# Order of work around the norms, the x-row store and the weight splits in a one-core vision tower

## The diff under test

- The two loads of the position rows are issued ahead of patches 7 to 9. The rows' names (`output_rows`) and the statistics of patches 4 to 6 are computed by DVE in front of the first norm, no longer after the third; ACT's roots and tap weights are put at other tiles to match.
- POOL makes the low halves of the first tap's weights earlier, and its first strip between those of the second and third. It takes chunk 3 behind strip 8.
- ACT's splits are placed elsewhere: during the projections at tiles 4, 5, 6; during the convolutions at 1, 3, 5, 9; none ahead of the first output copy; the copies for the experts (`copy_xa`) no longer stand behind a split; 15 chunks instead of 13 are left for the shared tiles, one per half tile.
- The x rows are stored behind the load of chunk 17 instead of chunk 11.
- The last norm's scaling moves from DVE to ACT, and half of `low_x`'s second write is replaced by zeros.
- The gate's square root comes behind shared tile 0; the router skips tile 0, and its counting and naming come one tile later.

```diff
-HIGH_SHARED = (2, 2, 2, 2, 2, 2, 1, 0, 0, 0)
+HIGH_SHARED = 15
-COUNT_AT, NAME_AT = 3, 7
+COUNT_AT, NAME_AT = 4, 8
 # SyncE
+            for q in range(2):
+                sp.dma_start(pos_sb[:, q, :, :]..., spots[q]...).then_inc(s_pos, 16)
             for t in range(KEPT, TILES):
                 ...
                 load_patches(t)
-            for q in range(2):
-                sp.dma_start(pos_sb[:, q, :, :]..., spots[q]...).then_inc(s_pos, 16)
-            for c in range(RING, 12):
+            for c in range(RING, 18):
                 load_chunk(sp, c)
             ...
             store_tokens(sp, x_places, xr_words, 0, TILES, s_rows)
-            for c in range(12, NX * CHUNKS):
+            for c in range(18, NX * CHUNKS):
                 load_chunk(sp, c)
 # POOL
+            tap_lows(0)
             pool.wait_ge(taps_ps, 2)
             ...
-            for k in range(3):
-                ...
+            tap_lows(1)
+            build_strip(0)
+            tap_lows(2)
             ...
                 build_strip(n)
+                if n == STRIPS:
+                    split_low(CHUNKS)
 # ACT
-                if t in (4, 6, 8):
+                if t in (4, 5, 6):
                     split_high(1)
             ...
-                if n >= STRIPS:
+                if n in (1, 3, 5, 9):
                     split_high(1)
             ...
             def high_x(k):
+                act.wait_ge(nb_ready, k + 1)
+                for t in range(t0, t1):
+                    act.activation(tok1(t), h_tok[:, t, :], ACT.Identity, scale=rstd[:, t:t + 1], bias=nbias[:, t:t + 1]).then_inc(n_ready, 1)
             ...
             act.wait_ge(vr_ready, 2 * NG + 2)
-            split_high(1)
             copy_o(0)
             ...
             high_x(2)
-            split_high(1)
             for t in range(0, TILES, 2):
                 copy_xa(t)
-            split_high(1)
+            act.activation(warm, eps[:, 0:1], ACT.Exp)
+            split_high(NX * CHUNKS - HIGH_SHARED - done[0])
             ...
-            act.wait_ge(gate_softplus, 1)
-            act.activation(gs[:, 5, :], gs[:, 4, :], ACT.Sqrt).then_inc(gate_root, 1)
             for s in range(TILES):
                 ...
                 high(s, 0)
+                if 2 * s < HIGH_SHARED:
+                    split_high(1)
                 silu(s, 1)
                 ...
                 high(s, 1)
-                split_high(HIGH_SHARED[s])
+                if s == 0:
+                    act.wait_ge(gate_softplus, 1)
+                    act.activation(gs[:, 5, :], gs[:, 4, :], ACT.Sqrt).then_inc(gate_root, 1)
+                if 2 * s + 1 < HIGH_SHARED:
+                    split_high(1)
 # DVE
-            for t in (4, 5):
-                patch_stats(t)
+            dve.wait_ge(s_front, NFRONT)
+            output_rows()
+            for t in (4, 5, 6):
+                patch_stats(t)
             first_norm(0)
-            patch_stats(6)
+            patch_stats(7)
             second_norm(0)
-            patch_stats(7)
-            third_norm(0)
             for t in (8, 9):
                 patch_stats(t)
-            dve.wait_ge(s_front, NFRONT)
-            output_rows()
+            third_norm(0)
             first_norm(1)
             ...
-            def fourth_norm(k):
+            def fourth_root(k):
                 root(3, k)
-                normalize(h_tile, 3, k)
+                dve.scalar_tensor_tensor(out=nbias[:, t0:t1], in0=mv[:, t0:t1, 0], scalar=-1.0, in1=rstd[:, t0:t1], op0=ALU.mult, op1=ALU.mult).then_inc(nb_ready, 1)
             ...
             def router(s, hh):
-                next(choosing if ...)
+                if s > 0:
+                    next(choosing if ...)
```

More of the change, by code:

```diff
@@ L78 @@
 SEQUENCE = ((1, 0), (2, 0), (1, 1), (2, 1), (1, 2), (2, 2), (3, 0), (3, 1), (3, 2))
-ROOTS = ((0, 0), (1, 0), (2, 0), (0, 1), (0, 2), (1, 1), (2, 1), (1, 2), (2, 2), (3, 0), (3, 1), (3, 2))
+ROOTS = ((0, 0), (1, 0), (0, 1), (2, 0), (0, 2), (1, 1), (2, 1), (1, 2), (2, 2), (3, 0), (3, 1), (3, 2))
 X_BANKS = (0, 5)
@@ L178, in build @@
         gr = sb("gr", [P, 4, TILES])
+        nbias = gs[:, 13, 2 * NROWS:2 * NROWS + TILES]
+        warm = gs[:, 13, 2 * NROWS + TILES:2 * NROWS + TILES + 1]
         chan_cols = gs[:, 13, 0:2 * NROWS].rearrange("p (j r) -> p j r", j=2)
@@ L278, in build @@
         y_rows = nc.dram_tensor("y_rows", [ROWS + P, D], F32).ap()
-        (rows_turned, rows_copied, s_small, s_rest, s_front, s_id, s_chan, s_wlin, s_pos, s_beta, beta_clear, cols_set, taps_ps, u_normed, s_out, ones_set,
+        (rows_turned, rows_copied, s_small, s_rest, s_front, s_id, s_chan, s_wlin, s_pos, s_beta, beta_clear, cols_set, taps_ps, u_normed, nb_ready, s_out, ones_set,
          dve_c, act_c, pool_c, wg_ready, win_exp, hw_ready, habs_ready, hsum_ready, xf_turned,
@@ L293, in build @@
          h_turned, ha_copied, hb_copied, down_done, y_copied, s_base, id16_set) = (sem(name) for name in """
-            rows_turned rows_copied s_small s_rest s_front s_id s_chan s_wlin s_pos s_beta beta_clear cols_set taps_ps u_normed s_out ones_set dve_c act_c pool_c wg_ready win_exp hw_ready
+            rows_turned rows_copied s_small s_rest s_front s_id s_chan s_wlin s_pos s_beta beta_clear cols_set taps_ps u_normed nb_ready s_out ones_set dve_c act_c pool_c wg_ready win_exp hw_ready
             habs_ready hsum_ready xf_turned xf_copied shift_ps shift_set wc_ready where_ready
@@ L404, in _ @@
                 sp.dma_start(dst, src).then_inc(s_front, 16)
+            for q in range(2):
+                sp.dma_start(pos_sb[:, q, :, :].rearrange("p j n -> p (j n)"), spots[q].to_broadcast([P // 2, 2, TH * D])).then_inc(s_pos, 16)
             for t in range(KEPT, TILES):
@@ L409, in _ @@
                 load_patches(t)
-            for q in range(2):
-                sp.dma_start(pos_sb[:, q, :, :].rearrange("p j n -> p (j n)"), spots[q].to_broadcast([P // 2, 2, TH * D])).then_inc(s_pos, 16)
             for c in range(RING):
                 load_chunk(sp, c)
-            for c in range(RING, 12):
+            for c in range(RING, 18):
                 load_chunk(sp, c)
@@ L488, in _, with tap_lows @@
             pool.wait_ge(pos_ready, 1)
+            def tap_lows(k):
+                pool.wait_ge(tap_high, 2 * k + 2)
+                pool.tensor_tensor(w_taps[:, k, 1, :], lin[k][0].rearrange("p a n -> p (a n)"), w_taps[:, k, 0, :], ALU.subtract).then_inc(tap_low, 1)
+                pool.wait_ge(tap_low, 2 * k + 1)
+                pool.tensor_tensor(w_taps[64:P, k, 2, :], lin[k][1][64:P, :, :].rearrange("p a n -> p (a n)"), w_taps[64:P, k, 2, :], ALU.subtract).then_inc(tap_low, 1)
+                pool.wait_ge(tap_low, 2 * k + 2)
+                pool.wait_ge(beta_high, 2 * k + 2)
+                pool.tensor_tensor(w_taps[96:97, k, 3, :], beta[96:97, 2 - k, :, :].rearrange("p a n -> p (a n)"), w_taps[96:97, k, 3, :], ALU.subtract).then_inc(beta_low, 1)
+                pool.wait_ge(beta_low, k + 1)
+            tap_lows(0)
             pool.wait_ge(taps_ps, 2)
@@ L538, in split_low @@
                 pool.wait_ge(lo_split, c + 1)
-            for n in range(STRIPS - 1):
+            for n in range(1, STRIPS - 1):
                 build_strip(n)
@@ L549, in _ @@
                 build_strip(n)
-            for c in range(CHUNKS, NX * CHUNKS - 2):
+                if n == STRIPS:
+                    split_low(CHUNKS)
+            for c in range(CHUNKS + 1, NX * CHUNKS - 2):
                 split_low(c)
@@ L673, in _ @@
                 copy_patches(t)
-                if t == 3:
-                    tap_weights(0)
+                if t in (3, 5, 7):
+                    tap_weights((t - 3) // 2)
                 if t == 4:
+                    sqrt(0, 0)
                     copy_taps()
[L678 to L683, removed]
+                if t == 6:
+                    sqrt(1, 0)
+                if t == 7:
+                    sqrt(0, 1)
+                if t == 8:
+                    sqrt(2, 0)
+            sqrt(0, 2)
             high_u(0)
@@ L766, in _ @@
             copy_o(6)
+            copy_o(8)
             sqrt(3, 0)
-            copy_o(8)
             copy_o(9)
-            split_high(1)
             high_x(0)
@@ L874, in root @@
                 link(dve.reciprocal(rstd[:, t0:t1], std[:, t0:t1]))
[L876 to L880, removed]
             def h_tile(t):
@@ L1030, in _ @@
                 if t == TILES - 1:
+                    low_v(t - 1)
                     dve.wait_ge(proj_done, t + 1)
@@ L1034, in _ @@
                     largest_x(t)
-                    low_v(t - 1)
                     low_v(t)
@@ L1057, in _ @@
             link(dve.memset(vr[:, :, 3 * P + DT:ROW], 0.0))
+            link(dve.memset(xr[:, :, 3 * P + DT:ROW], 0.0))
             def finish(n):
@@ L1096, in add_o @@
                 norm_stats(h_tile, k)
-            def fourth_norm(k):
+            def fourth_root(k):
```

(15 more changed lines are left out.)

## What the kernel has to compute

```python
out = layernorm(p, ln1_g, ln1_b); out = einsum('bnp,pe->bne', out, W) + b
out = layernorm(out, ln2_g, ln2_b); h = concat([cls, out]) + pos_embed
u = _layernorm(h)
z = conv3(u @ W_lin.T + b_lin);  v = z[2D:] + u.T;  xs = z[:D], z[D:2D]
for i in range(2):
    v = v + softmax(xs[i], axis=1) * _fft_conv(h_filt[i], v, Bmat[i])
h = h + v.T + v.T @ W_out.T + b_out
f = _layernorm(h)
scores = sqrt(softplus(f @ gate_w)); indices = top_k(scores + gate_bias, 2)
y = silu(min(f @ w1s, 10)) * clip(f @ w3s, -10, 10) @ w2s
routed = sum over the chosen experts of weight * expert(f)
h = h + y + routed
```

## Where the time went without the edit

| | |
|---|---|
| median of three runs | 456.55 us (456.51 to 456.94) |
| the profiled execution, its span | 458.25 us, 456.4 us |
| busy: PE, weight loads | 75%, 58% |
| busy: DVE, ACT, POOL | 66%, 48%, 52% |
| mean granted TensorE clock | 0.916 of full speed |
| chain that ended last | PE 43%, DVE 20%, ACT 8% |

### Profiler output for the unedited kernel

The page is one execution under the profiler, slowest core; times in us unless marked ns, Lnnn a source line. Parts: engine busy times, 40 slices in busy tenths (PEclk is TensorE's granted clock), DMA queues, the critical chain, the costliest instruction groups (busy, mean ns, idle before and its releaser), DMA issues.

```text
span 456.4 us, 9107 instructions
## 1 busy us (share of the span) xinstructions
PE 342.6 (75%) x3056; PEld 263.3 (58%) x3057; DVE 303.4 (66%) x679; ACT 220.5 (48%) x427; POOL 236.1 (52%) x185
## 2 busy tenths in 40 slices
PE   4997419879699171066676679999989998999881
PEld 3887407657599161054444457777766776776660
DVE  2656997757668457057979987766666665666660
ACT  1368105476434464176456534555545445554440
POOL 3528999943397847053565652044444343444321
PEclk9999958979899786577899999999999999999997
DMA  8774000002400660951546401332222222222214
GB/s 273 228 220 94 0 0 1 1 1 69 123 1 1 190 172 19 244 165 40 160 141 190 121 1 36 81 55 42 42 30 36 39 42 42 40 31 38 35 16 97
DMA packets 24809, 36.04 MB, mean 79 GB/s; under 512 B 3970, under 2 KB 17268, under 8 KB 24756
## 3 DMA queue, kind: packets, MB, share of 16 engines
q1 hardware_dynamic: 18448, 28.46, 22.0%
q0 software_dynamic: 4992, 5.97, 8.5%
q10 hardware_dynamic: 1332, 1.12, 0.8%
HBM read 30.84 MB, written 5.59 MB: 80 GB/s over the span
## 4 chain that ended last, share of the span: by engine, by line
PE 43%; DVE 20%; ACT 8%; issue 4%; DMA 3%; SPq 1%; POOL 1%; POOLq 0%; DVEq 0%; ACTq 0%
PE ps L1355 35%; PE ps L1580 5%; DVE front L1289 2%; DVE ps L1283 2%; ACT slots L604 2%; DMA stage<-in_w 2%; DVE ps L1276 2%; ACT front L793 1%; PE ps L1563 1%; SPq L387 1%; DVE stat L866 1%; DMA y_rows<-front,y_at 1%; DVE ps L879 1%; POOL slots L537 1%; POOL slots L536 1%
## 5 line engine op out<-in xcount | busy, mean ns | idle before, releaser
L1355 PE MATMUL ps<-slots,front 128*128 (+1 forms) x1168 | 153.4, 283 | 7.6 <-DVE front L1289 3.6
L1355 PEld LDWEIGHTS ps<-slots,front 128*128 128x128 f16 x1168 | 101.7, 98 | 38.5 <-issue 10.4
L563 POOL DMA_INDIRECT y_rows<-front,y_at x26 | 41.2, 1585 | 83.0 <-DVE front L1305 80.3
L787 ACT ACTIVATE front<-ps 128x384 f32<-128x384 f32 x72 | 35.2, 489 | 63.6 <-PE ps L1355 63.6
L537 POOL TENSOR_TENSOR slots<-stage,slots 128x768 f16<-128x768 f32 (+1 forms) x27 | 52.1, 1930 | 20.9 <-ACT slots L606 19.1
L1289 DVE TENSOR_TENSOR front<-ps,front 128x384 f16<-128x384 f32 x72 | 40.1, 557 | 33.9 <-ACT front L793 33.6
L364 POOL TENSOR_TENSOR slots<-diag,h 128x1280 f16<-128x1280 f16 x24 | 55.9, 2331 | 6.4 <-PE ps L1355 4.6
L793 ACT ACTIVATE front<-ps 128x384 f16<-128x384 f32 x72 | 35.3, 490 | 48.6 <-DVE ps L1283 48.5
L1580 PE MATMUL ps<-id,front 128*128 128x128 f16 x432 | 36.3, 220 | 27.4 <-DVE front L1289 23.7
L536 POOL TENSOR_TENSOR slots<-stage,slots 64x768 f16<-64x768 f32 x18 | 29.9, 1659 | 52.1 <-ACT slots L604 51.7
L1355 PE MATMUL ps<-slots 128*128 128x192 f32 (+10 forms) x480 | 50.3, 266 | 3.7 <-issue 3.7
(11 more groups left out here) (243 smaller groups left out, 450.2 us busy)
## 6 DMA issues: line engine op xcount, KB each, us to landing
stage<-in_w SPq DMA_DIRECT2D x18, 384.0 KB, 3.6
stage<-in_w SPq DMA_DIRECT2D x36, 192.0 KB, 4.3
stage<-in_w SPq DMA_DIRECT2D x9, 576.0 KB, 4.9
slots<-in_xtok SPq DMA_DIRECT2D x10, 384.0 KB, 6.6
front<-in_pos SPq DMA_DIRECT2D x2, 480.0 KB, 5.6
out<-y_rows SPq DMA_DIRECT2D x1, 888.0 KB, 4.7
x_rows<-front SPq DMA_DIRECT2D x6, 144.0 KB, 2.7
y_rows<-h_tok SPq DMA_DIRECT2D x8, 108.0 KB, 2.4
```

The costliest lines, as they stand in the source:

```text
L563: pool.indirect_dma_start(y_rows, bass.IndirectOffsetOnAxis(y_at[:, i:i + 1], 0), ybuf[:, i % 2, :], None, compute_op=ALU.add).then_inc(s_ ...
L787: act.activation(sg[:, hh, :], ps[:, hh, 0:HI], ACT.Silu).then_inc(silu_done, 1)
L1355: return pe.matmul(o, lhsT, rhs, start=first, stop=last, skip_group_check=True)
```

## Timing with the edit

Run time went down by 5.0%.

The changed kernel takes 435.43 us (median of four executions: 431.43, 435.39, 435.47, and one of 1201.22 that nothing explains and that is left out of the ratio; without it the median is 435.39), and the kernel before, run beside it, 456.75 us (456.51 to 457.56): the ratio is 0.9501, with a 95% interval of 0.9436 to 0.9566. The forecast was 431 us, between 423 and 441.

The account below looks back on a forecast made before the run. Routed tiles from about 275 us were taken as PE-bound and untouched; ahead of them, one chain through the stages sets the end. Terms 8 + 5 + 2 + 13 - 3 = 25 us gave 431 us, range 423 to 441.

Parts of the forecast that it names:

- The front: Before the projections: row numbers moved into DVE's 7.85 us idle time before the first norm leave the chain; 8 us won.
- The output projection: PE idled 5.84 us for ACT's copy behind a split awaiting its chunk; putting that split behind three copies wins 5 us.
- The last norm: Ten normalizations take DVE about 4 us; ACT must do them in the same chain, between splits; 2 us won.
- The store: PE's 16.70 us idle, from x rows issued before chunk 12's load, shrinks to some 3 us of copies; 13 us won.
- The shared tiles: Two more splits, one more router tile, two further table loads and the store in the weight stream: 3 us lost.
- The rival: Shared tiles become bound by the weight stream, ACT waiting for each chunk; about 460 us; chance of slower 0.04.

## Review

### Why the prediction was right, and what in it was wrong

The kernel became 21.3 us faster (456.75 to 435.43 us) mainly because the stages ahead of the last norm's end became shorter, and not because of the gap that was closed behind them. With that gap put back (the normed rows stored early and ACT's weight splits ahead of its copies, both as before, with 14 chunks left for the shared tiles instead of 15), the changed kernel still took 435.26 us: in that trace the gate's matmuls ended 17.5 us earlier than in the kernel before, and the ten shared tiles were 4.8 us shorter. With everything ahead of the convolutions put back alone it took 441.65 us, so 6.2 us are shown to be the front's; the rest is read from the traces and was not undone alone.

The forecast of 431 us, 423 to 441, held; its sum was 25 us. In the changed kernel's own trace the gate's matmuls end 30.35 us earlier (168.49 instead of 198.84 us), the shared tiles behind them give 7.6 us back (91.0 us instead of 83.5), and the routed tiles stay as they were. That the sum came so close was in part luck. It credited 13 us to the gap, which won nothing. Against that, the gate came 17.5 us earlier without the gap where the other three terms made 15, and the shared tiles were then 4.8 us shorter where 3 us of loss had been forecast.

**The front** was forecast at 8 us, from moving the row numbers into DVE's idle time before the first norm. With the whole front put back as before, the changed kernel took 441.65 us, 6.2 more; with the row numbers alone put back, 438.64, 3.2 more. The two profiles show more, 11.55 us at the start of the convolutions, but the profiled execution before starts them latest of the four kernels profiled with the old front (115.35 to 119.74 us). The direction and the reason were right: DVE's row numbers, 8.6 us beside POOL's strips, became 2.56 us beside short POOL operations, at a place where DVE had idled, and PE started the projections at 55.45 instead of 66.25. Only part of these 10.8 us reached the end: with the row numbers alone put back, PE started 5.55 us later and the convolutions 2.0 us later.

**The output projection** (5 us, from a copy that stood behind a split that waited for its chunk) came out so in the trace: the first output projection gained 5.1 us over the transposes ahead of it. **The last norm** (2 us) did so only by the choice of its start: from DVE's first add to the last write it fell from 16.2 to 14.2 us, but 1.6 us were lost just ahead of that add, and from the first output projection to the last write only 0.35 us were won. Neither was undone alone, so that their share of the end was not shown.

**The store** was forecast at 13 us, from a gap of 16.70 us in PE ahead of the gate that would shrink to about 3. As a wait it was read correctly: the stretch from the norm's last write to the gate fell from 17.5 to 4.5 us, 13.0 us. As a gain it was credited wrongly. The gap could be closed by storing the normed rows later in the weight stream or by putting ACT's copies ahead of its weight splits; either alone made the kernel before 11.7 or 13.6 us faster. In the changed kernel, with both undone, the gap was back (17.76 us of idle PE, the gate 12.9 us later) and the time was 435.26 us, the same. The shared tiles then took 78.7 us instead of 91.0: the splits that ACT and POOL did in the gap no longer ran beside DVE, whose same 142 instructions took 66.1 us instead of 75.4. The kernels agree with this reading, though none changed POOL's work alone: the store moved alone in the kernel before left POOL's 25 instructions in the shared tiles as they were, and there nearly the whole gap was won. A part of the gap was hidden by the late root: with the root early, closing the gap won 4.3 us (431.71 to 427.39). In the change as it stands, the gain does not hang on the gap.

**The shared tiles** were the term that was mis-sized: 3 us lost in the forecast, 7.6 in the trace, against which the stages ahead gained 30.35 where the forecast had 28. That makes 2.3 of the 4.4 us by which 435 lies over 431; most of the rest is that the profiled execution before was 1.7 us over the forecast's starting time. Of the two further table loads in the forecast one is new, the other stood in the gate before. Two items carry the loss. With the gate's root ahead of tile 0 and the router a tile earlier, the changed kernel took 427.39 us: that delay cost 8.0 us, and it showed in the last three shared tiles (19.8 us instead of 14.8), where five more microseconds of DVE's routing lay, more than in the table loads of tile 0: without routing, tile 0 was no shorter (18.6 us from the gate's matmuls to tile 1, 17.3 with it), and at the end a tile without routing took 5.40 us instead of 8.95. With two weight splits of ACT put back ahead of the copies, and the store left late, it took 429.32: their place behind the copies, in front of the gate's exponential, cost 6.1 us, with intervals that just touch; the first hidden tile then started 4.35 us behind the gate's matmuls instead of 10.3. Whether the two costs add was not tried. On the other side stands a gain: with root, store and these two splits all as before, the shared tiles took 77.5 us against 83.5 in the kernel before. The splits spread over half tiles are the likely reason, but no run changed them alone.

**The rival**, that the weight stream would bind the shared tiles because of the store in its middle, did not come about: in the shared tiles ACT waited for a chunk's load once, for 1.8 us (before once, 1.5), and with the store early again the kernel took 432.16 us, with executions between 430.09 and 436.11 that overlap the changed kernel's.

### What to carry to other kernels

A gap in the chain is worth its length only if no other engine uses it: before crediting it, ask which work is done in it, and beside what that work will run afterwards. When two edits cure the same wait, count it once, and try each edit alone in the changed kernel as well as in the old one; here one alone took 429.32 us and both together 435.43. Work that is postponed (a root, a router step) costs where it ends, not where it was taken from: look at the last tiles before the next stage for what has been pushed into them.

### What the hardware showed that was not expected

Tiny VectorE operations can grow ten- to thirteenfold beside GpSimd. An operation of 80 columns took 0.24 us with GpSimd idle and 2.44 us beside a weight split; one of 74 columns went from 0.24 to 3.09 us beside a single GpSimd addition of 4.26 us; eleven small operations on row numbers took 8.6 us beside GpSimd's strips and 2.56 beside its short operations. Over the shared tiles the same 142 VectorE instructions took 66.1 us beside 44.2 us of GpSimd and 75.4 beside 53.3; in the kernel before they took 70.3 beside 44.2, so GpSimd's busy time alone does not set it.

TensorE's clock is part of what a stage gives back. In the shared tiles of the changed kernel the granted clock averaged 0.85, with the gap reopened 0.91, and in the kernel before 0.94. Ten matmuls at 250.76 us, soon behind 3.14 us of idle time that ended at 249.26, took 3.22 us, and the same ten at 255.64 took 1.79. Windows of the changed kernel, PE alone (stretch, length, busy time and instructions, granted clock, DMA share, GB/s), inside each of the two:

```profile
250.80:253.80 3.00, 3.00 (x12) 0.52 0.00 0
255.70:257.20 1.50, 1.50 (x12) 1.00 0.00 0
```

The granted clock was 0.52 in the first, close to the lower of its two levels (1.2 of 2.4 GHz), and 1.00 in the second. VectorE's stretched cast of 2.23 us stands in the idle time ahead of it, so here one slow small operation probably cost PE twice. Idle time alone does not tell: behind 3.68 us of it the same 30 matmuls of the projections took 6.49 us at a granted clock of 0.56 in the changed kernel, and 3.84 at 1.00 with the row numbers put back.

A table load on ScalarE took 1.28 us, and the next activation started within 0.03 us of its end. The Trainium skill, page "ScalarE: Activation LUTs", section "What ACT_TABLE_LOAD costs", gives about 1283 ns for the load, which the trace has too, and about 2.66 us with a drain, which it does not: from the end of one activation at 171.45 to the start of the next at 172.76 there are 1.31 us.
